# Decay exponents made eight channels at a time, early rows of two pairs on two queues, last stores on two queues

## What was changed

The decays are no longer made at the start for all channels. GpSimd makes those of channels 8 to 15 once the first taps are out of VectorE (`krow_done`), and in the first six bodies those of the eight channels two bodies ahead; ScalarE turns them into decays at the end of the third pair of the body. The loop is one body shorter, and the last two bodies are written out. The early rows are loaded for two pairs instead of four, one batch of each pair on SyncE's queue and one on ScalarE's; the late rows likewise, in one load each, and pairs 2 and 3 are loaded whole afterwards. Of the last channel's two stores one goes out from ScalarE's queue. In the start, the transposes of the second pair move ahead of the dummy products, which are three instead of five, and the second `finish_kernels` moves behind the five small VectorE operations that prepare the length mask.

```diff
+        def load_rows(queue, b, channels, done):
+            queue.dma_start(xc[b * C + channels.start:b * C + channels.stop, 0:2, :], xc_pairs[b, channels, 0:2, :]
+                            ).then_inc(done, 16)
+        def store_part(queue, q, k, h, g, done):
+            queue.dma_start(chunk_rows(xcd, q, h, g), yst[g * B:(g + 1) * B, k % 2, h]).then_inc(done, 16)
...
+        def decays_left(i):
+            return not isinstance(i, int) or i + 2 < BODIES
...
-        def decay_arguments(own_engine, n):
-            own = (first_channels, other_channels)[n]
-            count = own.stop - own.start
+        def decay_arguments(own_engine, own, done):
...
# SyncE, last body, k == 1
-                        for b in range(2):
-                            load_rows(b, slice(0, EARLY), slice(0, PG), early_rows)
+                        load_rows(sp, 0, slice(0, EARLY), early_rows)
# SyncE, behind the last body
-            store_y(BODIES - 1, PG - 1)
+            store_channel(BODIES - 1, PG - 1, 0)
+            sp.wait_ge(last_added, 1)
+            store_part(sp, PAIRS - 1, PG - 1, 1, 0, y_last)
             sp.wait_ge(y_stored[0], 64 * (PAIRS // 2))
...
-            for b in range(2):
-                load_rows(b, slice(EARLY, C), slice(0, 1), late_first)
-            for b in range(2):
-                load_rows(b, slice(EARLY, C), slice(1, PG), late_rest)
+            load_rows(sp, 0, slice(EARLY, C), late_rows)
...
+            for q in range(2, PG):
+                load_pair(q)
# GpSimd
             angles(pool, nc.gpsimd, 0)
-            decay_arguments(nc.gpsimd, 1)
-            pool.wait_ge(mag_arg[1], 1)
+            pool.wait_ge(krow_done, 1)
+            decay_arguments(nc.gpsimd, slice(GROUP, 2 * GROUP), mag_arg[1])
...
+                    if k == 0 and decays_left(i):
+                        decay_arguments(nc.gpsimd, bass.ds(i * GROUP + 2 * GROUP, GROUP), mag_arg[1])
# ScalarE
-            decays(1)
+            decays(slice(GROUP, 2 * GROUP), mag_arg[1], 1)
...
+                    if isinstance(i, int) and i == BODIES - 1 and k == 1:
...
+                        load_rows(act, 1, slice(0, EARLY), early_rows)
+                    if k == 2 and decays_left(i):
+                        decays(bass.ds(i * GROUP + 2 * GROUP, GROUP), mag_arg[1], i + 2)
...
+            nc.scalar.activation(gelu_first[:], cols[:, 0, 0:1], ACT.Gelu)
+            act.wait_ge(last_added, 1)
+            store_part(act, PAIRS - 1, PG - 1, 1, 1, y_last)
...
+            load_rows(act, 1, slice(EARLY, C), late_rows)
# VectorE
-                        if isinstance(i, int) and i == 0 and k == 0:
-                            dve.wait_ge(mag_done, 2)
+                        if k == 0:
+                            dve.wait_ge(mag_done, i + 2)
# TensorE
-            pe.wait_ge(xl_done, 1)
-            for _ in range(5):
+            transpose_x(0, 1)
+            for _ in range(3):
...
-                if k % 2 == 0 and q < PG:
+                if k == 0:
                     pe.wait_ge(early_rows, 32)
-                    pe.wait_ge(late_first if q == 0 else late_rest, 32)
-                elif k % 2 == 0:
-                    pe.wait_ge(xc_loaded[q % PG], 16 * (q // PG))
+                    pe.wait_ge(late_rows, 32)
+                elif k % 2 == 0 and q > 1:
+                    pe.wait_ge(xc_loaded[q % PG], 16 * (q // PG + (q % PG > 1)))
```

More of the change, by code:

```diff
@@ L116, in build_program @@
         krow = sb("krow", [P, RAD])
+        gelu_first = sb("gelu_first", [P, 1])
         xin = sb("xin", [P, PG, 2, DUOS, P])
@@ L179, in build_program @@
         early_rows = sem("early_rows")
-        late_first = sem("late_first")
-        late_rest = sem("late_rest")
+        late_rows = sem("late_rows")
         xt_done = sem("xt_done")
@@ L204, in build_program @@
         stored = [sem(f"stored{n}") for n in range(ZRING)]
+        xc_pairs = xc_rows.rearrange("(q b c) t -> b c q t", b=2, c=C)
+        def load_rows(queue, b, channels, done):
[3 more added lines that the diff above has]
+            queue.dma_start(chunk_rows(xcd, q, h, g), yst[g * B:(g + 1) * B, k % 2, h]).then_inc(done, 16)
         block = ctx.enter_context(nc.Block())
@@ L210, in bodies_of @@
             body(0)
-            with eng.Fori(1, BODIES - 1) as i:
+            with eng.Fori(1, BODIES - 2) as i:
                 body(i)
+            body(BODIES - 2)
             body(BODIES - 1)
@@ L232, in angles @@
             TS(nearest[:, 2], turns[:, 1], phase[:, 1:2], MAGIC, ALU.add, ALU.add).then_inc(maker, 1)
-        first_channels, other_channels = slice(0, AHEAD * QUAD), slice(AHEAD * QUAD, C)
-        def decay_arguments(own_engine, n):
-            own = (first_channels, other_channels)[n]
-            count = own.stop - own.start
+        def decay_arguments(own_engine, own, done):
             own_engine.tensor_tensor(
-                mag[:, :, own, :], par[:, 1, own].unsqueeze(1).unsqueeze(3).to_broadcast([P, 2, count, RAD]),
-                exps[:].unsqueeze(2).to_broadcast([P, 2, count, RAD]), ALU.mult).then_inc(mag_arg[n], 1)
+                mag[:, :, own, :], par[:, 1, own].unsqueeze(1).unsqueeze(3).to_broadcast([P, 2, GROUP, RAD]),
+                exps[:].unsqueeze(2).to_broadcast([P, 2, GROUP, RAD]), ALU.mult).then_inc(done, 1)
         @block.sync
@@ L262, in store_channel @@
             def store_channel(i, k, h):
[L263 to L267, removed]
+                sp.wait_ge(x_added, i * GROUP + (2 * k + h + 1))
                 for g in range(2):
-                    sp.dma_start(chunk_rows(xcd, i * PG + k, h, g), yst[g * B:(g + 1) * B, k % 2, h]
-                                 ).then_inc(y_last if last else y_stored[k % 2], 16)
+                    store_part(sp, i * PG + k, k, h, g, y_stored[k % 2])
             def store_y(i, k):
@@ L281, in load_weights @@
                                  w_sess[bass.ds(s, 1)].rearrange("s c n -> (s c) n")).then_inc(wb_loaded, 16)
[L283 to L287, removed]
             def load_first_x(k):
@@ L335, in body1 @@
                             sp.wait_ge(y_stored[n], 64 * (EARLY // 4))
-                        for b in range(2):
-                            load_rows(b, slice(0, EARLY), slice(0, PG), early_rows)
+                        load_rows(sp, 0, slice(0, EARLY), early_rows)
             bodies_of(sp, body1)
             store_y(BODIES - 1, PG - 2)
-            store_y(BODIES - 1, PG - 1)
+            store_channel(BODIES - 1, PG - 1, 0)
+            sp.wait_ge(last_added, 1)
+            store_part(sp, PAIRS - 1, PG - 1, 1, 0, y_last)
             sp.wait_ge(y_stored[0], 64 * (PAIRS // 2))
-            sp.wait_ge(y_stored[1], 64 * (PAIRS // 2 - 1))
-            sp.wait_ge(y_last, 64)
-            for b in range(2):
-                load_rows(b, slice(EARLY, C), slice(0, 1), late_first)
-            for b in range(2):
-                load_rows(b, slice(EARLY, C), slice(1, PG), late_rest)
+            sp.wait_ge(y_stored[1], 64 * (PAIRS // 2) - 32)
+            sp.wait_ge(y_last, 32)
+            load_rows(sp, 0, slice(EARLY, C), late_rows)
             def load_pair(q):
@@ L458, in waves, with decays @@
                                      ).then_inc(wave_done, 1)
-            def decays(n):
-                own = (first_channels, other_channels)[n]
-                act.wait_ge(mag_arg[n], 1)
+            def decays(own, arg, count):
+                act.wait_ge(arg, count)
                 nc.scalar.activation(mag[:, :, own, :], mag[:, :, own, :], ACT.Exp).then_inc(mag_done, 1)
@@ L472, in _ @@
             nc.scalar.copy(par[:, 0:2], ps_k[:, 1, 0:2 * C].rearrange("p (q h) -> p q h", q=2)).then_inc(par_done, 1)
-            decays(0)
+            decays(slice(0, GROUP), mag_arg[0], 1)
             waves(0)
@@ L500, in body1 @@
                         split_w(i, 2 * (k + 1) + 1)
+                    if isinstance(i, int) and i == BODIES - 1 and k == 1:
+                        act.wait_ge(tables_done, 1)
+                        for n in range(2):
+                            act.wait_ge(y_stored[n], 64 * (EARLY // 4))
+                        load_rows(act, 1, slice(0, EARLY), early_rows)
+                    if k == 2 and decays_left(i):
+                        decays(bass.ds(i * GROUP + 2 * GROUP, GROUP), mag_arg[1], i + 2)
             bodies_of(act, body1)
@@ L507, in _ @@
             nc.scalar.copy(ps_row[:], row_t[:].rearrange("p (n t) -> p n t", n=2)).then_inc(row_done, 1)
+            nc.scalar.activation(gelu_first[:], cols[:, 0, 0:1], ACT.Gelu)
+            act.wait_ge(last_added, 1)
+            store_part(act, PAIRS - 1, PG - 1, 1, 1, y_last)
+            act.wait_ge(y_stored[0], 64 * (PAIRS // 2))
+            act.wait_ge(y_stored[1], 64 * (PAIRS // 2) - 32)
+            act.wait_ge(y_last, 32)
+            load_rows(act, 1, slice(EARLY, C), late_rows)
             for k in range(STEPS):
@@ L588, in _ @@
             dve.wait_ge(par_done, 1)
-            decay_arguments(nc.vector, 0)
```

(5 more changed lines are left out.)

## What the kernel has to compute

```python
# layer 0
dtA = A * dt[:, None]                             # A, dt: of the channel
P = dtA[:, :, None] * arange(1024)
K = 2.0 * einsum('hn,hnl->hl', Ct, exp(P)).real   # 64 channels x 1024 taps
y = causal_conv(x, K) + x * D[:, None]            # written with FFTs of 2048
x = x + y * (arange(1024) < length)
# layer 1
h = gelu(einsum('bct,bch->bht', x * cmask, W_sess[sid]) + b_sess[sid])
x = x + (einsum('bht,hs->bst', h, W2) + b2) * (arange(1024) < seq_len)
```

## Where the time went without the edit

| | |
|---|---|
| time, median of 3 runs | 458.12 us |
| the profiled execution's own time | 457.11 us |
| its span | 455.4 us |
| TensorE busy | 414.5 us (91%) |
| VectorE busy | 326.7 us (72%) |
| ScalarE busy | 225.5 us (50%) |
| GpSimd busy | 186.1 us (41%) |
| mean HBM traffic | 227 GB/s |

### Its profile

The page is one execution under the profiler, slowest core; times in us unless marked ns, Lnnn a source line. Parts: engine busy times, 40 slices in busy tenths (PEclk is TensorE's granted clock), DMA queues, the critical chain, the costliest instruction groups (busy, mean ns, idle before and its releaser), DMA issues.

```text
span 455.4 us, 7897 instructions
## 1 busy us (share of the span) xinstructions
PE 414.5 (91%) x2272; PEld 250.5 (55%) x2272; DVE 326.7 (72%) x541; ACT 225.5 (50%) x302; POOL 186.1 (41%) x154
## 2 busy tenths in 40 slices
PE   2069999999999999999999999993999999999996
PEld 1036887878878778768767868861222222222221
DVE  6965998968966876967868865703577777777775
ACT  4339346455443544534544544600656565656563
POOL 4700434243243243234225224212456565656664
PEclk9999999999999999999999999996899999999999
DMA  3178498998989899889889989895279978898893
GB/s 75 27 213 255 126 296 241 261 271 260 247 246 264 231 264 264 231 238 268 244 234 271 256 232 291 221 185 111 75 234 261 267 254 239 255 268 250 242 288 138
DMA packets 96378, 103.52 MB, mean 227 GB/s; under 512 B 10078, under 2 KB 79846, under 8 KB 96358
## 3 DMA queue, kind: packets, MB, share of 16 engines
q1 hardware_dynamic: 64646, 88.02, 68.7%
q10 hardware_dynamic: 31712, 15.26, 12.4%
HBM read 69.41 MB, written 33.85 MB: 227 GB/s over the span
## 4 chain that ended last, share of the span: by engine, by line
SPq 30%; PE 29%; DMA 22%; DVE 8%; issue 7%; ACT 2%; ACTq 1%; POOL 1%; DVEq 0%
SPq L269 19%; PE ps_y L853 15%; DMA kr<-krow 15%; PE ps_t L861 14%; DMA xcd<-yst 4%; SPq L280 4%; SPq L279 3%; SPq L255 3%; DVE stack L601 1%; DMA wf<-kr 1%; DVE wl L672 1%; DVE yst L677 1%; POOL yst L421 1%; DMA ld<-in_L_cond_log_dt 1%; ACTq L441 0%
## 5 line engine op out<-in xcount | busy, mean ns | idle before, releaser
L421 POOL TENSOR_TENSOR yst<-yst,xin 128x512 f32<-128x512 f32 x63 | 82.4, 1329 | 168.1 <-DVE yst L677 167.9
L512 ACT ACTIVATE hid<-ps_y,cols 128x512 f32<-128x512 f32 x128 | 81.0, 684 | 73.6 <-PE ps_y L853 73.6
L801 PE MATMUL ps_y<-wh,xh 128*128 128x384 f32 (+2 forms) x320 | 114.7, 358 | 2.1 <-DVE wl L672 1.3
L431 POOL TENSOR_TENSOR z<-z,xc 128x512 f32<-128x512 f32 x63 | 80.0, 1270 | 61.4 <-DVE z L739 61.4
L801 PE MATMUL ps_y<-wh,xl 128*128 128x384 f32 (+2 forms) x320 | 104.2, 326 | 0.0
L672 DVE TENSOR_TENSOR wl<-wf,wh 128x896 fp32r<-128x896 f32 x64 | 69.8, 1095 | 47.7 <-ACT wh L485 47.5
L801 PE MATMUL ps_y<-wl,xh 128*128 128x384 f32 (+2 forms) x320 | 103.9, 325 | 0.0
L485 ACT CAST wh<-wf 128x896 fp32r<-128x896 f32 x64 | 58.5, 940 | 67.0 <-DMA wf<-kr 67.0
L853 PE MATMUL ps_y<-xc,wb 64*128 64x512 f32 x256 | 73.8, 655 | 7.9 <-DMA xc<-xcd 7.9
L801 PEld LDWEIGHTS ps_y<-wh,xh 128*128 128x128 f32 x320 | 60.1, 188 | 36.9 <-issue 26.4
L739 DVE SCALAR_TENSOR_TENSOR z<-ps_t,b_col,tmask 128x512 f32<-128x512 f32 x64 | 48.1, 751 | 44.3 <-PE ps_t L861 44.3
(11 more groups left out here) (122 smaller groups left out, 316.5 us busy)
## 6 DMA issues: line engine op xcount, KB each, us to landing
wf<-kr SPq DMA_DIRECT2D x31, 1024.0 KB, 6.9
xcd<-yst SPq DMA_DIRECT2D x128, 128.0 KB, 6.3
out<-z SPq DMA_DIRECT2D x31, 512.0 KB, 5.2
xin<-in_x ACTq DMA_DIRECT2D x116, 128.0 KB, 6.6
xc<-xcd SPq DMA_DIRECT2D x28, 512.0 KB, 4.4
wb<-in_L_cond_W_sess SPq DMA_DIRECT2D x64, 32.0 KB, 3.2
xin<-in_x SPq DMA_DIRECT2D x12, 128.0 KB, 3.1
xc<-xcd SPq DMA_DIRECT2D x2, 768.0 KB, 10.8
```

The costliest lines, as they stand in the source:

```text
L421: nc.gpsimd.tensor_tensor(own, own, xin[:, k // 2, k % 2], ALU.add).then_inc(x_added, 1)
L431: nc.gpsimd.tensor_tensor(z[:, m % ZRING, half], z[:, m % ZRING, half], xc[:, m % PG, half], ALU.add).then_inc(out_done, 1)
L512: nc.scalar.activation(hid[:, k % 2, b, :], ps_h[:, k % 2, b, :], ACT.Gelu, bias=cols[:, k // 2, b:b + 1]).then_inc(hid_done, 1)
L801: last = nc.tensor.matmul(dst, v[:, xs, h, cols], lags(w, (2 * k + h) % 4, c, duos), start=(c == 0 and t == 0), stop=False)
```

## On the chip

The kernel now needs 3.0% less time.

The changed kernel takes 444.70 us (median of 4 runs, 442.38 to 446.89) against 458.28 us before (median of 4); the ratio is 0.9702, 95% interval 0.965 to 0.9755. Its profiled execution, one of the four, has a span of 443.2 us against 455.4.

A forecast was written before the change was run, and what follows sets the result against it. TensorE, busy 33.00 of 33.00 us in the convolutions, starves in two stretches, the start and before the second layer, so gains there pass whole: -6.6 - 4.2 - 0.6 - 1.2 + 1.2 = -11.4, or 446.7 us, between 442.5 and 451.

The forecast's parts named there:

- The start: Path to the first taps: without GpSimd's 56-channel operation, all up to the first convolution moves up; 6.6 us gained in all.
- the rest of the start: Start: ScalarE decays no longer ahead of the second pair's copies, and two dummy products fewer, give about 0.7 us.
- The wait before the second layer: Seam between layers: half the early rows cut the 11.16 us store wait by 4.2 us; last stores side by side give 0.6.
- The masks' wait for the store: Before the second layer: 11.16 us in an earlier pair's stores become 7.0 with 1.25 MB instead of 2.0, 4.2 us less.
- the last two stores side by side: Before the second layer: issuing the last two stores side by side gives 0.6 us.
- The late rows: Before the second layer: the late rows still take their 2.13 us.
- The clock: First 13.8 us of the second layer: TensorE waits some 5 us less, so its 0.82 clock holds better, worth 1.2 us.
- The convolutions between: Six bodies: GpSimd's 1 us holding VectorE and ScalarE's exponential with table switch, charged 0.2 us each, 1.2 us.
- The way to the other side, 460 us: Bodies and seam: late Toeplitz copies cost TensorE 2 us in each of six bodies, seam stores stay slow; slower, chance 0.02.

## Looking back

### Why the prediction was right in total, and where its terms were off

The time fell from 458.3 to 444.7 us, 13.6 us, where 11.4 were forecast, and two causes of nearly equal size carry it. The first is that VectorE's 64 x 64 add on the way to the first taps no longer stands still for GpSimd's operation on 56 channels (6.12 us before, 0.22 now): putting that operation back into the start (with ScalarE's decays of them) costs 6.2 us (450.86 us). The second is that ahead of the second layer the rows of two pairs of sequences are loaded and not of four: loading those of four pairs again costs 7.1 us (451.78 us). That these two make 13.3 us is in part chance, as the second also has late rows that take longer than in the kernel before.

Below, a pair's mark is the start of its four half-width products. Between the two profiles 6.6 us were gained up to the first pair's mark, 6.3 from the last pair's to the second layer and 1.8 in it, and 2.6 were lost between the first and the last pair's marks: 12.2 us of span.

**The start: forecast 6.6 us, measured 6.6 to 7.4.** The step was that VectorE's add ended together with GpSimd's long operation because the two do not run side by side. It holds: with 0, 28 and 56 channels on GpSimd the add took 0.22, 3.10 and 6.12 us, each time until GpSimd's end, and leaving only that work out of the kernel before saved 4.8 us (454.33 against 459.11), though the add began 1.1 us later there (14.44 against 13.31 us), mostly for the setting to zero put in its place. The first convolution begins at 27.29 us instead of 34.25, and the third pair's mark comes at 45.8 instead of 53.3. The 5.9 us of the forecast for the add hold; the rest of the start, forecast 0.7 us, is worth some 1.6 us at the second pair's mark by an estimate (7.4 us earlier in the changed kernel, less the 4.7 and 1.1 of the kernel without that work). The Trainium skill, SBUF — State Buffer, "SBUF: two separate sides", calls the port pair that the two engines share an "exclusive lock" and not a split of bandwidth, held for the whole instruction. The three durations agree: the add waits for the end, it does not slow down by a share.

**The wait before the second layer: forecast 4.8 us off, measured 6.3, by other parts than forecast.** The step was that the stores of the earlier pair wait behind the early rows in proportion to their volume, which left 7.0 of 11.16 us. The direction is right and volume is the cause: with four pairs' rows again, on two queues, the chain stood 11.59 us in those stores, and the stretch from the last pair's mark to the second layer was 21.5 us, as against 14.1 (20.4 before the change). The size failed because only half of the wait was on the path. From the last convolution's end to the second layer's first product the kernel before took 14.7 us and the changed one 8.4, and the parts are these:

- The masks' wait for the store: 5.5 us before, none now. The 11.16 us begin 5.7 us ahead of the last convolution's end, so stores that land in time leave nothing. Forecast 4.2 us off, measured 5.5.
- From the masks to the last store's landing: 6.5 us before, 4.4 now, as the first half's mask no longer comes together with the second's. The 0.6 us forecast for the last two stores side by side did not come by themselves. With four pairs' rows the last store was on its own queue too and the masks came together, and that way took 6.47 us as in the kernel before: one issue of 0.63 us was spared, but the last store took 3.05 us to land instead of 2.38. No run puts these stores back on one queue.
- The late rows: held constant at 2.13 us, they took 3.66, as the load is of two pairs. Another 0.4 us were saved in issuing them.

In the kernel before, the masks and the last store stand in the chain like this:

```profile
307.01 0.76 DVE yst L677
...
311.10 2.38 DMA xcd<-yst
```

Part of the 6.3 us is luck of this one profile. Its last pair came 2.0 us late, which gives earlier stores time to land. From the next to last pair's mark to the second layer it took 27.4 us before and 23.1 in the changed kernel, and 22.4 to 22.7 in three other kernels with two pairs' rows, whose last pair was not late. That is 4.3 us off here and 4.7 to 5.0 there: the forecast total of 4.8 is about met, but by terms that were each off.

The second queue for the early rows had no part that can be measured: with both batches from SyncE the kernel took 444.55 us. The Trainium skill, DMA: Bandwidth & Descriptors, "Issuing engines are not separate DMA queues", says that DMAs from either engine run on the same 16 engines and that spreading them saves only the time to issue; this run agrees.

**The clock: forecast 1.2 us, measured 1.8.** TensorE stood idle 7.9 us before the second layer and its first eight products took 3.79 us at a granted clock of 0.50, that is 1.2 GHz. Now it idles 1.5 us, they take 1.99 us, and the clock stays at 1.00. With four pairs' rows again it idled 9.0 us and needed 3.79 again. The row of each kernel around the second layer's start (before, then changed) shows it:

```profile
316.00:320.00 4.00, 3.79 (x10) 1.35 (x12) 0.00 (x0) 1.26 (x2) 0.00 (x0) 0.50 0.47 76
```

```profile
306.00:310.00 4.00, 3.50 (x16) 1.07 (x15) 0.56 (x1) 2.42 (x4) 0.00 (x0) 1.00 0.37 145
```

**The convolutions between: charged 1.2 us, lost 2.6 in the profile.** The charge was for GpSimd's hold on VectorE and ScalarE's switches of tables in six bodies. These cost 0.8 us, if anything: the 28 gaps from the third pair to the next to last took 236.8 us in the mean of three kernels with that work and 236.0 in the mean of five without, within ranges that overlap (236.4 to 237.2 and 235.2 to 237.0), and leaving it out gave 443.45 us against 444.7, two times whose intervals overlap (the first with a start some 1.1 us longer). The larger part was not foreseen: 2.0 us at the last pair, whose mark came 8.99 us behind the one before instead of 7.00; no other profile shows more than 7.37. Its Toeplitz load, issued at 278.41 us, took 9.34 us where it had taken 6.4. ScalarE's batch of early rows goes out 0.5 us behind it, as on ScalarE's queue nothing makes it wait for that load:

```profile
278.76 0.95 ACT L485 CAST wh<-wf 128x896 fp32r<-128x896 f32 x1 [3.33 <-DMA wf<-kr]
278.92 0.38 ACTq L209 DMA_DIRECT2D xc<-xcd  x1
...
287.76 1.78 ACT L485 CAST wh<-wf 128x896 fp32r<-128x896 f32 x2 [4.46 <-DMA wf<-kr]
```

The four kernels that issue this batch there show 9.3, 7.4, 7.8 and 7.7 us for the load, the four that don't (the one before, its two variants with less work on GpSimd, and the one with a single queue) 6.4 to 6.5. So it slows the load by 1 to 3 us, and only the slowest of the four made TensorE wait long. What pushed that one over the edge isn't settled.

**The way to the other side, 460 us,** needed 2 us in each of six bodies and a wait before the second layer as long as before. Neither came: the bodies cost about 0.8 us in all, and that wait went.

### What to carry to other kernels

A tiny operation that takes as long as a big one of a neighbour engine, and ends with it, is a hold and not work: cut the big one into pieces and place them where the held engine isn't on the path, as one large operation here cost near 6 us, and the same work in seven small ones about 1, if that. A prefetch that may start early is free only as far as its bytes do not stand before something on the path: load what the next stage needs first, and the rest after the last store. When a wait is to be shortened, ask how much of it lies behind the point that the path would have reached without it, for that is what the wait itself can give: here 5.5 of 11.16 us. Then ask what its end spreads out again, such as two masks that no longer come together.

### What the runs showed of the hardware that was not expected

GpSimd's setting to zero, which reads nothing, held VectorE's operations with one input of 64 x 64. Under one of 3.08 us (the kernel before without the 56 channels' exponents) two of them took 1.71 and 1.57 us instead of 0.25 and 0.24 and ended just after it, while six 64 x 1 operations under it went on at their own pace (1.08 us together, 1.18 before). Under a shorter one of 2.65 us (the changed kernel without the decays in the bodies) the same two took 1.48 and 1.35 us, again until just after its end. The Trainium skill, SBUF — State Buffer, "Who interferes with whom", counts `tensor_scalar` among the operations of VectorE that can take the shared pair, which fits, though no run here tells their modes apart.

The early rows move slowly. In the kernel before, the DMA engines were busy for the whole of two stretches and moved half of what they moved just ahead of them:

```profile
288.00:292.00 4.00, 4.00 (x23) 2.78 (x23) 2.42 (x3) 1.82 (x3) 2.52 (x2) 1.00 0.91 284
...
296.00:300.00 4.00, 4.00 (x25) 3.19 (x24) 0.00 (x0) 0.00 (x0) 1.85 (x2) 1.00 1.01 141
300.00:304.00 4.00, 4.00 (x19) 2.57 (x19) 0.00 (x0) 0.00 (x0) 0.00 (x0) 1.00 1.04 141
```

At that rate 1.5 MB take about 11 us, an estimate that fits the 11.16 us for which they held a store. Why they go at 141 GB/s was not tried.

In every profile the gaps between the pairs' marks are 7.9 and 8.3 us in turn from the fourth pair on for five to nine gaps, and the later ones up to the last pair are 7.9 to 10.7, with ScalarE waiting for the Toeplitz load and the DMA engines 0.89 busy in a stretch of 33 us before the change and 0.93 after it. That the transfers then set the pace fits these rows; it was not tested.
